# First scan by batches, with eight half-width FFN chunks in its second half

## The edit

The first scan (half 0) takes batch 0 in its steps 0 to 7 and batch 1 in steps 8 to 15, two states to a step, so that a step's tiles keep their 128x1024 shape. Batch 0's result is gated, added, normalised and routed in steps 8 to 11. Its 256 tokens pass the first eight FFN chunks with whole fp32 weights, one unit to a step from step 12 on; four of them lie in the scan and four behind it, ahead of the loop. Batch 1 passes those chunks later, at 256 tokens, as units put between full ones: three where the second scan pauses and five after. Gate and up of an early unit share one bank. The sums of the first FFN lie by batch in banks 0 and 3. The folds all end within the scan, and the loop of units starts at step 3 of the second scan instead of step 4.

```diff
-AHEAD = 4
-TURN, MOVE = 4, 8
-WHOLE, PLAIN = 4, 14
-PAUSED = (8, 12)
+AHEAD = 3
+TURN, MOVE = 4, 7
+EARLY = 8
+WHOLE, RING = EARLY, 4
+PLAIN = EARLY + 16
+FULL_RUN = 4
+PAUSED = tuple(EARLY + FULL_RUN + (FULL_RUN + 1) * i for i in range(3))
...
+        late_halves = [(c, 0, 1) for c in range(EARLY)]
+        full = [(c, 0, None) for c in range(EARLY, FFN0_CHUNKS)]
+        units0 = [(c, 0, 0) for c in range(EARLY)]
+        for i in range(len(PAUSED)):
+            units0 += full[FULL_RUN * i:FULL_RUN * (i + 1)] + late_halves[i:i + 1]
+        full, late_halves = full[FULL_RUN * len(PAUSED):], late_halves[len(PAUSED):]
+        units0 += full[:1]
+        for i in range(len(late_halves)):
+            units0 += late_halves[i:i + 1] + full[i + 1:i + 2]
...
+        def batch_at(i):
+            return i // (DS // HB)
+
+        def two_at(i):
+            return 2 * (i % (DS // HB))
+
+        def step_tile(h, t):
+            if h == 1:
+                return t[:, :, :]
+            return t[:, :, :].rearrange("p c t -> p (c t)").rearrange("p (n c s) -> p n c s", n=2, c=EH)
...
             # ScalarE, scan_decay
+                if h == 0:
+                    b = batch_at(n)
+                    for k in range(2):
+                        for c in range(EH):
+                            m = two_at(n) + k
+                            last = e.activation(out[:, k, c * SEQ + 1:(c + 1) * SEQ],
+                                                delta[:, h, c, b * SEQ + 1:(b + 1) * SEQ], ACT.Exp,
+                                                scale=decay[:, c, m:m + 1])
...
             # ScalarE, order in the first scan
+                if n >= DS - 2:
+                    scan_decay(1, n - DS + 2)
                 for k in folds_at.get(n - 1, ()):
                     copy_fold(k)
+                if n == 9:
+                    keep_x(0)
+                    move_logits(2, 0)
+                if n == 10:
+                    activate_gate(0)
+                    raise_route(2, 0)
+                if n == 11:
+                    keep_first_routes()
+                if n >= DS - 4:
+                    activate_gate(n - DS + 5)
...
             # VectorE, order in the first scan and behind it
+                if n == 8:
+                    gate_y(0, range(1))
+                    add_y(0, range(1))
+                if n == 9:
+                    normalise_x(2, 0)
+                if n == 10:
+                    find_eight(2, 0)
+                if n == 11:
+                    weigh_eight(2, 0)
+                if n >= DS - 4:
+                    multiply_hidden(n - DS + 4)
+                scan_read(0, n)
+                if n == 11:
+                    move_route(2, 0)
             scan_state(1, 0)
+            gate_y(0, range(1, HB))
+            add_y(0, range(1, HB))
+            multiply_hidden(4)
             scan_read(1, 0)
             scan_state(1, 1)
+            normalise_x(2, 1)
+            multiply_hidden(5)
...
             # the queue of loads: one row load for two states of one batch
+            def load_rows(t, row, h, n, name):
+                if h == 1:
+                    load(t[:, :], rows(bc_dram[row + n:row + n + 1, HT:2 * HT], P), name)
+                    return
+                row += two_at(n)
+                load(t[:, :].rearrange("p (n s) -> p n s", n=2),
+                     bc_dram[row:row + 2, columns(batch_at(n))].partition_broadcast(P), name)
```

More of the change, by code:

```diff
@@ L209, in build @@
         scan_end = top[0]
+        top[0] = region_of["decay_t0"]
+        early_hidden = [place(f"early_hidden{i}", [P, SEQ]) for i in range(3)]
+        early_gated = [place(f"early_gated{i}", [P, SEQ]) for i in range(2)]
+        early_route = place("early_route", [P, 4, SEQ])
+        assert top[0] <= region_of["decay_t3"]
         for i, parts in enumerate((("u_sb", "delta"), ("delta_u", "z_gate"))):
@@ L328, in build, with early, batches, width @@
         muls = [sum(routed[:u + 1]) for u in range(len(units))]
+        def early(u):
+            return u < EARLY
+        def batches(u):
+            return range(HB) if batch_of[u] is None else (batch_of[u],)
+        def width(u):
+            return SEQ * len(batches(u))
+        def tokens(u):
+            return slice(batches(u)[0] * SEQ, batches(u)[0] * SEQ + width(u))
+        def first_on(u, b):
+            return u == (0 if b == 0 else EARLY)
+        def last_on(u, b):
+            return u == max(v for v in range(FIRST1) if b in batches(v))
         pieces, piece_freed, piece_of, out_piece = [], [], {}, {}
@@ L386, in step_at @@
         def step_at(u):
-            return u + AHEAD - sum(v <= u for v in PAUSED)
-        split_in0 = {u: u + 3 for u in range(1, FFN0_CHUNKS - 1)}
-        split_in0.update({u: u + 2 for u in range(FFN0_CHUNKS, U0)})
+            return u - EARLY + AHEAD - sum(v <= u for v in PAUSED)
+        split_in0 = {u: u + 3 for u in range(EARLY - 3, FIRST1 - 1)}
+        split_in0.update({u: u + 2 for u in range(FIRST1, U0)})
         split_in_attention = {1: U0 + 2, 2: U0 + 3, 3: U0 + 4, 4: U0 + 5}
@@ L563, in y_sum @@
                 tile = read_out[3 if n < 0 else n % 4]
-                by_batch = (h, n) == (0, DS - 1)
-                if not by_batch:
-                    at.wait_ge(*(("skip", h + 1) if n < 0 else ("read", h * DS + n + 1)))
+                at.wait_ge(*(("skip", h + 1) if n < 0 else ("read", h * DS + n + 1)))
+                if h == 1 and n < 0:
+                    at.wait_ge("state", DS + 1)
+                if h == 0 and n >= 0:
+                    ps, two = bank[y_bank(h, batch_at(n))], step_tile(h, tile)
+                    for l in range(SEQ // P):
+                        for c in range(EH):
+                            for i in range(2):
+                                last = e.matmul(ps[:, l * DI + c * P:l * DI + (c + 1) * P],
+                                                two[:, i, c, l * P:(l + 1) * P], identity[:, :], is_transpose=True,
+                                                start=False, stop=n % (DS // HB) == DS // HB - 1 and l + c + i == 3)
+                    last.then_inc(sem("y_sum"), 1)
+                    return
                 for b in range(HB):
-                    if by_batch:
-                        at.wait_ge(*(("read_first", 1) if b == 0 else ("read", DS)))
-                    ps = take(b, ("y_added", 2 * h + b + 1)) if n < 0 else bank[b]
+                    ps = take(y_bank(h, b), ("y_added", 2 * h + b + 1)) if n < 0 else bank[y_bank(h, b)]
                     for l in range(SEQ // P):
@@ L613, in add_products, with turn_x_batch @@
                 return last
+            def turn_x_batch(b):
+                at.wait_ge("x_norm", nth_norm(2, b))
+                ps = take(CHAIN_BANK[b], ("xt_whole", b + 1))
+                for w in range(WH):
+                    for j in range(2):
+                        last = e.transpose(ps[:, w * SEQ + j * P:w * SEQ + (j + 1) * P],
+                                           x_norm[:, 2 * b + j, w * P:(w + 1) * P], identity[:, :])
+                last.then_inc(sem("x_turn"), 1)
             def turn_x(k, w, ring=(0, 1)):
-                at.wait_ge("x_norm", k - 1)
+                at.wait_ge("x_norm", nth_norm(k))
                 ps = misc(("xt", k, w), ("xt_lo", 2 * (k - 2) + w + 1), ring)
@@ L640, in route_logits, with turn_logits @@
                 last.then_inc(sem("logits"), 1)
-            def turn_logits(k, ring=(0, 1)):
+            def turn_logits(k, ring=(0, 1), b=None):
                 r = router_of(k)
                 n = E0 if r < 2 else E1
[L645 to L649, removed]
+                at.wait_ge("route_t", nth(k, b))
+                freed = ("logits_kept", nth(k, b)) if r < 2 else ("affinity", r - 1)
+                ps = misc(("logits_t", r), freed, ring) if k > 2 else take(CHAIN_BANK[b], freed)
+                for i, j in enumerate(chunks_of(b)):
+                    last = e.transpose(ps[:, i * n:(i + 1) * n], route_t[0:n, j * P:(j + 1) * P], identity[0:n, 0:n])
@@ L650, in turn_logits, with turn_route @@
                 last.then_inc(sem("logits_turn"), 1)
-            def turn_route(k, ring=(0, 1)):
+            def turn_route(k, ring=(0, 1), b=None):
                 r = router_of(k)
                 n = E0 if r < 2 else E1
[L655 to L658, removed]
-                last.then_inc(sem("route_turn"), 1)
@@ L661, in gate_up_whole @@
[L661 to L667, removed]
+                at.wait_ge("route_w", nth(k, b))
+                freed = ("route_rows", nth(k, b))
+                ps = misc(("route", r), freed, ring) if k > 2 else take(CHAIN_BANK[b], freed)
+                for i, j in enumerate(chunks_of(b)):
+                    last = e.transpose(ps[0:n, i * P:(i + 1) * P], route_w[:, j, 0:n], identity[:, :])
@@ L675, in gate_up_whole, with first_sums @@
                     last.then_inc(sem(name), 1)
+            def first_sums(u, b):
+                if b == 1:
```

(101 more changed lines are left out.)

482 lines of the change are left out of this document (263 added, 219 removed).

## The program it belongs to

```python
x = x + ssm(ctx, z=layernorm(x))        # selective scan, 256 channels, 16 states
x = x + ffn0(layernorm(x))              # top 8 of 32 experts, expert width 96
x = x + cross_attention(layernorm(x), ctx)
x = x + ffn1(layernorm(x))              # top 2 of 16 experts, and two shared

def step(state, xs):                    # over the 256 tokens of each batch
    d_t, B_t, C_t, u_t = xs
    dA = jnp.exp(d_t[..., None] * A)
    state = state * dA + (d_t * u_t)[..., None] * B_t[:, None, :]
    return state, jnp.einsum('ben,bn->be', state, C_t)

# ffn0: every expert on every token, weighted by the masked routing
sel_w, sel_e = top_k(x @ gate_w.T, 8)
masked_w = zeros.at[rows, sel_e].set(softmax(sel_w))
h = silu(einsum('th,eih->tei', x, w_gate)) * einsum('th,eih->tei', x, w_up)
out = einsum('tei,ehi->th', h * masked_w[:, :, None], w_down)
```

## The kernel as it stood

| what | value |
|---|---|
| median of 3 runs | 666.03 us |
| the profiled execution's time | 665.7 us |
| its span | 663.9 us |
| TensorE busy | 611.1 us (92%) |
| VectorE busy | 481.4 us (73%) |
| ScalarE busy | 412.2 us (62%) |
| GpSimd busy | 307.0 us (46%) |
| share of TensorE in the chain that ended last | 66% |
| share of VectorE in it | 16% |

### Its profile

The page is one execution under the profiler, slowest core; times in us unless marked ns, Lnnn a source line. Parts: engine busy times, 40 slices in busy tenths (PEclk is TensorE's granted clock), DMA queues, the critical chain, the costliest instruction groups (busy, mean ns, idle before and its releaser), DMA issues.

```text
span 663.9 us, 11187 instructions
## 1 busy us (share of the span) xinstructions
PE 611.1 (92%) x3740; PEld 510.7 (77%) x3740; DVE 481.4 (73%) x1047; ACT 412.2 (62%) x846; POOL 307.0 (46%) x306
## 2 busy tenths in 40 slices
PE   6656779999999999999999999999999998899994
PEld 2355545666777888888888999999889988789983
DVE  5999999999975665556457766677668875785464
ACT  4886667675345545445567877786867768744441
POOL 1466640122344344445446656675554788440314
PEclk9689989999999999999999999999999999999998
DMA  7587864667564264444329432233100213255654
GB/s 201 183 258 269 292 215 147 207 200 224 150 203 134 80 192 138 137 154 154 103 76 353 168 104 81 80 112 128 33 33 34 61 61 97 81 177 156 179 177 129
DMA packets 58135, 98.90 MB, mean 149 GB/s; under 512 B 7000, under 2 KB 26976, under 8 KB 58080
## 3 DMA queue, kind: packets, MB, share of 16 engines
q1 hardware_dynamic: 56544, 94.00, 45.1%
q0 software_dynamic: 1536, 4.20, 2.0%
HBM read 78.51 MB, written 19.66 MB: 148 GB/s over the span
## 4 chain that ended last, share of the span: by engine, by line
PE 66%; DVE 16%; ACT 7%; issue 6%; DMA 2%; POOL 2%; POOLq 0%; DVEq 0%; SPq 0%; ACTq 0%
PE bank L101 18%; PE bank L102 17%; PE bank L103 17%; DVE state L1552 7%; PE bank L893 3%; PE bank L981 3%; ACT bank L1092 2%; PE bank L945 2%; DVE read_out L1562 1%; DVE u_sb L1477 1%; PE bank L687 1%; PE bank L574 1%; ACT probs L1348 1%; DMA w_raw<-in_ffn_w 1%; DVE head_out_lo L1468 1%
## 5 line engine op out<-in xcount | busy, mean ns | idle before, releaser
L2176 POOL TENSOR_TENSOR w_lo<-w_raw,w_hi 128x512 fp32r<-128x512 f32 (+1 forms) x78 | 120.6, 1548 | 154.3 <-ACT w_hi L1056 79.7
L101 PE MATMUL bank<-xt_hi,w_hi 128*128 128x512 f32 x256 | 104.6, 409 | 1.6 <-POOL w_lo L2176 1.0
L103 PE MATMUL bank<-xt_hi,w_lo 128*128 128x512 f32 x256 | 100.9, 394 | 0.0
L102 PE MATMUL bank<-xt_lo,w_hi 128*128 128x512 f32 x256 | 100.8, 394 | 0.0
L1056 ACT ACTIVATE w_hi<-w_raw 128x512 fp32r<-128x512 f32 (+1 forms) x78 | 56.6, 726 | 46.3 <-PE bank L103 45.0
L1348 ACT ACTIVATE probs<-scores,row_min 128x256 f32<-128x256 f32 x128 | 63.8, 501 | 17.4 <-DVE row_min L1990 17.4
L2289 POOL TENSOR_TENSOR probs<-probs,row_scale 128x512 f32<-128x512 f32 x64 | 66.6, 1040 | 5.0
L1990 DVE CUSTOM_DVE_ANT_0 scores<-bank,mask_bias 128x256 f32<-128x256 f32 x128 | 48.8, 419 | 17.3 <-PE bank L103 17.3
L1056 ACT ACTIVATE probs_t_hi<-bank 128x512 fp32r<-128x512 f32 x64 | 38.2, 597 | 32.6 <-PE bank L893 32.3
L101 PEld LDWEIGHTS bank<-xt_hi,w_hi 128*128 128x128 f32 x256 | 48.2, 188 | 12.4 <-POOL w_lo L2176 3.6
L103 PEld LDWEIGHTS bank<-xt_hi,w_lo 128*128 128x128 f32 x256 | 48.0, 188 | 11.8
(11 more groups left out here) (260 smaller groups left out, 1817.6 us busy)
## 6 DMA issues: line engine op xcount, KB each, us to landing
w_raw<-in_ffn_w SPq DMA_DIRECT2D x46, 384.0 KB, 3.7
b_rows<-bc_scratch SPq DMA_DIRECT2D x32, 256.0 KB, 5.0
c_rows<-bc_scratch SPq DMA_DIRECT2D x32, 256.0 KB, 4.0
w_raw<-fold_scratch SPq DMA_DIRECT2D x32, 256.0 KB, 2.8
experts<-in_ffn_w SPq DMA_DIRECT2D x16, 384.0 KB, 4.1
route_bc<-route_scratch SPq DMA_DIRECT2D x31, 192.0 KB, 3.4
slots_scratch<-nothing SPq DMA_DIRECT2D x2, 2944.0 KB, 13.2
slots_in<-slots_scratch SPq DMA_DIRECT2D x22, 256.0 KB, 2.9
```

The source lines that it names most:

```text
L101: e.matmul(out, w_hi, m_hi, start=first, stop=False)
L102: e.matmul(out, w_hi, m_lo, start=False, stop=False)
L103: return e.matmul(out, w_lo, m_hi, start=False, stop=last)
L2176: e.tensor_tensor(lo[:, 0:n], w_raw[(p - WHOLE) % RAW][:, 0:n], hi[:, 0:n].bitcast(F32), ALU.subtract).then_inc(sem("w_lo"), 1)
```

## On the chip

New time over old: 1.0985, so slower.

The changed kernel takes 732.67 us (727.91 to 734.6, nine runs) against 666.59 us before: a ratio of 1.0985, 95% interval 1.0961 to 1.1009. It is slower by 66 us. The profiled execution took 735.19 us, with a span of 733.4 us where it was 663.9 us.

The account below looks back on a forecast made before the run. The prediction took VectorE to set the first scan's pace and the array to bound the stretch after the scans. Saving 18.8 us against three costs of 4 us gave 666.0 - 18.8 + 12 = 659 us, between 648 and 669.

Parts of the forecast that it names:

- Eight half units move into the array's idle time, and 18.8 us go: First scan: eight half units, the work of four full ones, leave the array-bound stretch for idle array time, saving 18.8 us.
- The gain itself: Array-bound stretch after the scans: four full units' work fewer at 4.69 us each, 18.8 us less.
- Eight late half units, 4 us: Batch 1's eight half units read each weight tile for half the tokens, costing 0.5 us over 2.35 us each, 4 us.
- Routing in two parts, 4 us: Routing by batch repeats VectorE's chain of small dependent operations, costing about 4 us, a guess.
- ScalarE's tables, 4 us: Last four first-scan steps: Exp and Silu alternate, two 1.28 us table changes per step, costing about 4 us in all.
- the 1.3 us assumed: Last four first-scan steps: ScalarE's decays take 1.3 us per step, before 2.56 us of table changes.
- The strongest way to the other side: ScalarE's tables and the row loads, 2 us in each of eight steps, 675 us: First scan's second half becomes bound by tables and row loads; 2 us more per step gives 675 us; slower had 0.18.

## Review

### Why the prediction was wrong

The main cause: in steps 8 to 15 of the first scan, into which the change puts gating, norm, routing and the first FFN units of batch 0 (the first 256 tokens), VectorE no longer runs free but stands in a circle with the array, ScalarE and the load queue. Those steps took 26.2 us before and 67.4 us after, 41 of the 69.5 us by which the profiled spans differ, with VectorE idle half of the time. With batch 0's work moved behind the scan they took 39.2 us; with the folds of attention weights from step 8 on, the early units' table changes and the late weight fetches taken away but batch 0's work kept in, 40.9 us and 693.8 us for the kernel instead of 732.7.

- **"Eight half units move into the array's idle time, and 18.8 us go."** This is the step that failed, together with the 4 us for the routing ahead of them (below). Idle time was counted, not the order of the work. An array idle for 4.4 us of 20 can take a unit at no cost only if nothing on VectorE waits for that unit in the same step. Here VectorE's next read of the scan stood behind a product that needed ScalarE's gate, which needed the array's matmuls, which needed weights and the end of the last unit, since all early units share one bank. The longest such round took 13.2 us, where a step of the kernel before had been 3.6 us. The three intervals from step 12 to step 15 took 26.7 us instead of 11.8, and 14.4 us with batch 0's work moved out. A step that holds a unit's two products and no wait, 4.1 us, is not in the changed kernel; it appeared once with the table changes taken away, and twice in a row with folds, table changes and late weights taken away.
- **The gain itself.** From the first product of the loop of units to attention's start it was 226.8 us and is 224.0: 2.8 us, not 18.8 less the price of the late halves. VectorE sets the pace while the second scan lasts, and the loop has 13 of its steps instead of 12, so that part grew from 71.7 to 80.8 us. Behind the scan it is 11.9 us shorter. There the array, now with half units between full ones, was idle for 6.5 us in 48 (260 to 308 us) where it had been idle for 0.2 in the same length before (184 to 232 us).
- **Eight late half units, 4 us.** Not measured alone. In the same 48 us VectorE waited 4.0 us for a late route load, so the 6.5 us of idle array are not the half units' price alone.
- **Routing in two parts, 4 us.** As instructions it is small: 1.3 us for finding the eight of one batch. As waits it was not: VectorE waited 6.4 us for the turned scan result, 6.1 us for the logits and 6.7 us for the exponentials of batch 0 alone, the latter with four copies of folds ahead of them in ScalarE's queue. The steps that hold this chain, 8 to 12, took 40.7 us instead of 14.5: 26 of the 41 us. With batch 0's work moved behind the scan they took 24.8 us, so about 16 us are the chain's, where the prediction had 4, and about 10 us are there without it.
- **ScalarE's tables, 4 us.** The mechanism held, the size did not: with a plain copy in place of the early units' Silu the kernel took 721.6 us, 11 us less, and the steps 55.5 us instead of 67.4. I had counted only ScalarE's own work above the length of a step; six table loads of 1.28 us stand in these steps, 7.7 us, and without them more than that was gone. The decays too were longer than the 1.3 us assumed: two states and one batch take four instructions and 1.65 us. The rows around one change:

```profile
88.96 1.28 ACT L1376 ACT_TABLE_LOAD   x1
90.25 0.38 ACT L1376 ACTIVATE early_gated<-bank 128x256 f32<-128x256 f32 x1
90.66 1.28 ACT L1324 ACT_TABLE_LOAD   x1
91.95 0.31 ACT L1324 ACTIVATE route_a<-route_a 128x128 f32<-128x128 f32 x1
```

  The Trainium skill (ScalarE: Activation LUTs, What ACT_TABLE_LOAD costs) puts a switch at about 1.28 us for the load and 1.38 us for a drain. This trace has the 1.28 us, and a load at 90.66 us right behind a gate that ended at 90.63, so no second part is seen here and the measured price is 1.28 us.
- **"The strongest way to the other side: ScalarE's tables and the row loads, 2 us in each of eight steps, 675 us."** The right place and the right sign, but a third of the size and only part of the cause. Each step lost about 6 us on average; taking the table changes away gave back 11.9 us over the seven. The row loads were small: with batch 0's work moved behind the scan and two banks for the folds the steps still took 30.5 us, 4.3 more than before, with the DMA engines at a share of 1.01 from 60 to 80 us. That the loads make these 4.3 us is a reading of one trace, not tested alone.
- **What the prediction did not look at:** the folds of attention weights went from two banks to one, as the early units took the other. That one line, put into the kernel before, costs 7 us (673.3 against 666.0). In the kernel with batch 0's work behind the scan, giving the second bank back shortened the steps from 39.2 to 30.5 us and the kernel from 724.4 to 720.4 us.
- **Behind the scan,** another 26 us were lost between the second scan's first instruction and the loop's first product (22.4 us before, 48.5 after). Four early units stand there, and 12.5 us are one wait: ScalarE's gate behind the rounding of a weight piece that was fetched late, and behind two decays with a table change each way. With both reordered that wait was 4.8 us; the kernel's time, 728.5 us, can't be told from 732.7.
- **The array's clock,** which the prediction did not look at either, is part of each round. The granted clock was 0.76 on average in these steps, where it had been 1.00. The same work of a fold, from the changed kernel's trace, once at a granted clock of 1.00 (2.4 GHz) and once at 0.50 (1.2 GHz):

```profile
62.34 1.12 PE L920 MATMUL bank<-fold_raw,fold_t 128*128 128x512 f32 x2 [0.69 <-ACT fold_sb L1201]
...
69.29 2.07 PE L920 MATMUL bank<-fold_raw,fold_t 128*128 128x512 f32 x2 [0.75 <-ACT fold_sb L1201]
```

  The chain through the steps is array work for about 39 of the 67.4 us. At 0.76 of the full clock that is, by an estimate from these figures (39 times 0.24), some 9 us more than at 1.00. No run had these waits at the full clock, so the share is not shown; with folds, table changes and late weights away the clock was still 0.83 and the steps took 40.9 us.

What stays open is how much of the circle's length is the lower clock, and how the loss between step 15 and the loop splits between the early units' single bank and the rest; an early pair of banks was not tried.

### What to carry to other kernels

Before work is moved into another stage's idle time, follow the semaphores once around: if an instruction of the engine that sets the pace has to wait in its queue for the moved work, the step becomes as long as the whole circle, and everything else in the queues on the way (copies, table loads, fetches behind row loads) is added to it. Keep two banks for what goes to and fro between the array and ScalarE. Letting the pace-setting engine consume such a result one or two steps later is what the traces suggest; it was not tried here. A gain that is read off busy shares is an upper bound; the price is read off the queue order.

### What the runs showed of the hardware

- The granted clock fell while the array's busy time stayed about the same, so busy time hides the loss. From 60 to 80 us it was 1.00 with 15.58 us busy in 112 matmuls before, and 0.67 with 15.37 us busy in 64 after. A pair of fold matmuls that took 1.12 us at one time took 2.07 us at another. Of the changed kernel's executions the three with a mean clock of 0.937 took 734.6 to 736.9 us and the one at 0.949 took 730.9; the fastest, 727.9 us, had 0.946, so the clock does not order them all.
- The parts of the loss did not add up. The late folds taken away alone were worth 16.5 us, the table changes 11.1 and the late weights 6.4, which adds up to 34.0; all three at once were worth 38.8. For the seven steps alone, 26.2 us before, the order by batches with folds in one bank gave 13 us more, batch 0's work without the folds from step 8 on 17 us, and both 41 us.
- From 60 to 80 us rows for two states of one batch moved 296 GB/s at a DMA share of 1.01 (batch 0's work behind the scan, two banks for the folds), where rows of a whole half had moved 296 GB/s at 0.93 in the kernel before. Over the whole program the changed kernel's profile counts 37,360 packets under 2 KB instead of 26,976.
- VectorE's read of the scan state, 128x1024, took 1.38 us in six of seven steps of the kernel before. With batch 0's work behind the scan and two banks for the folds it took up to 2.87 us where it ran beside most of a late GpSimd drive of the same shape.
